# Softmax attention in a fused transformer kernel: score tiles of one sequence and two heads without masks, and the gate's weights as eight columns of the output projection

**Profiler page.** How to read it: one execution, slowest core, us unless ns; L and a number is a source line. 1 busy time by engine, 2 the same in 40 slices (tenths; PEclk the granted TensorE clock), 3 DMA queues, 4 the chain that set the end, 5 groups by cost and what they waited for, 6 DMA issues and landing times.

```text
span 668.6 us, 18421 instructions
## 1 busy us (share of the span) xinstructions
PE 626.4 (94%) x5450; PEld 539.6 (81%) x5450; DVE 480.8 (72%) x2159; ACT 380.0 (57%) x973; POOL 411.5 (62%) x714
## 2 busy tenths in 40 slices
PE   8999999968999989999988999999789999999993
PEld 5889999936778669999985787878567886999993
DVE  2676776767999878998861434333799998798984
ACT  2586776747888536566514333331578874556661
POOL 5465668955488764888852122230547887577896
PEclk9999999998999999999998999999999999999998
DMA  5871001160122362333231000001411222433320
GB/s 136 305 257 34 17 17 34 40 212 18 32 82 82 87 199 82 96 92 88 60 116 31 21 22 17 24 16 32 128 33 61 77 89 85 128 84 91 92 80 23
DMA packets 57946, 53.81 MB, mean 80 GB/s; under 512 B 7708, under 2 KB 52165, under 8 KB 57533
## 3 DMA queue, kind: packets, MB, share of 16 engines
q1 hardware_dynamic: 51050, 36.19, 19.0%
q0 software_dynamic: 5568, 12.96, 5.6%
q10 hardware_dynamic: 1234, 3.55, 1.4%
HBM read 31.33 MB, written 19.83 MB: 77 GB/s over the span
## 4 chain that ended last, share of the span: by engine, by line
PE 61%; DVE 16%; POOL 8%; issue 7%; ACT 3%; DMA 2%; DVEq 1%; SPq 0%; POOLq 0%; ACTq 0%
PE bank L1608 9%; PE wide L1619 6%; PE wide L1794 5%; PE wide L1767 4%; PE wide L619 4%; PE bank L1780 4%; POOL sorted_dram L1509 3%; PE bank L1619 3%; POOL rstd L1495 3%; PE wide L155 2%; PE wide L636 2%; PE wide L663 2%; PE bank L672 2%; PE wide L485 2%; DVE stats L537 2%
## 5 line engine op out<-in xcount | busy, mean ns | idle before, releaser
L1608 PE MATMUL bank<-zt,late 128*128 128x128 f32 x624 | 84.7, 277 | 2.2 <-DVE hid_f L1670 2.2
L1509 POOL DMA_INDIRECT sorted_dram<-rows_e,pos x64 | 66.1, 1033 | 23.8 <-issue 15.9
L1608 PEld LDWEIGHTS bank<-zt,late 128*128 128x128 f32 x624 | 76.5, 192 | 4.1 <-DVE hid_f L1670 3.6
L1551 POOL TENSOR_TENSOR rstd<-var_e,half_neg 128x1 f32<-128x1 f32 x78 | 60.8, 779 | 16.5 <-DVE var_e L1679 14.3
L1631 ACT ACTIVATE late<-we 128x512 f32 x80 | 50.5, 631 | 23.6 <-PE bank L1608 19.4
L1619 PE MATMUL wide<-late,hid_f 128*128 128x128 f32 x416 | 55.1, 275 | 0.0
L1746 POOL TENSOR_TENSOR var_m<-mvs,eps 128x2 f32<-128x2 f32 x16 | 3.1, 194 | 79.0 <-DVE mvs L1847 79.0
L1619 PEld LDWEIGHTS wide<-late,hid_f 128*128 128x128 f32 x416 | 50.6, 192 | 0.1
L1558 POOL DMA_INDIRECT out<-xout,dest x39 | 40.6, 1042 | 11.0 <-issue 10.8
L1851 DVE COPY late<-wide 128x1024 f32<-128x1024 f32 x16 | 19.6, 1224 | 38.3 <-PE wide L1794 38.3
L1558 POOL DMA_INDIRECT x_dram<-xout,dest x39 | 40.4, 1037 | 8.7 <-issue 8.6
(11 more groups left out here) (298 smaller groups left out, 1942.1 us busy)
## 6 DMA issues: line engine op xcount, KB each, us to landing
rows_e<-sorted_dram SPq DMA_DIRECT2D x78, 128.5 KB, 2.1
xa<-x_dram SPq DMA_DIRECT2D x9, 640.0 KB, 5.7
we<-L_ffn_W SPq DMA_DIRECT2D x16, 256.0 KB
x_dram<-xout SPq DMA_DIRECT2D x32, 128.0 KB, 1.8
early<-late SPq DMA_DIRECT2D x128, 32.0 KB
sorted_dram<-L_attn_a_x ACTq DMA_DIRECT2D x2, 1028.0 KB
rows_e<-L_ffn_b SPq DMA_DIRECT2D x1, 1024.0 KB
hid_f<-L_ffn_b ACTq DMA_DIRECT2D x1, 1024.0 KB
```

The source lines that it names most:

```text
L1509: nc.gpsimd.indirect_dma_start(sorted_dram[n][:, :], bass.IndirectOffsetOnAxis(ap=pos[:, p % 3, t:t + 1], axis=0), pay[:, p % PAYS, t, :], ...
L1551: nc.gpsimd.tensor_tensor(rstd[:, s % 3, 0:1], var_e[:, s % 3, :], half_neg[:, 0:1], ALU.pow).then_inc(g["rstd"], 1)
L1608: last = nc.tensor.matmul(to[:, (m % 2) * P:(m % 2 + 1) * P], we_t[:, c1, m * P:(m + 1) * P], zt[:, c1, 0, 0:P], start=True, stop=True)
```

**Timings so far.**

| what | value |
| --- | --- |
| time, median of 3 runs (lowest, highest) | 672.33 us (670.96, 673.49) |
| the profiled execution's own time | 670.38 us |
| its span | 668.6 us |
| mean granted TensorE clock | 0.988 of full speed |
| busy share of the span: PE, DVE, ACT, POOL | 94%, 72%, 57%, 62% |

**Task.**

```python
# x: (16, 256, 128) float32; D = 128, H = 4 heads of 32, E = 8 experts
def _mha(x, Wqkv, bqkv, Wo, bo):          # attention over the 16 positions of one of 256 columns
    S, B, _ = x.shape
    qkv = x @ Wqkv.T + bqkv
    q, k, v = jnp.split(qkv, 3, axis=-1)
    to_heads = lambda t: t.reshape(S, B, H, hd).transpose(1, 2, 0, 3)
    q, k, v = (to_heads(q), to_heads(k), to_heads(v))
    scores = jnp.einsum('bhqd,bhkd->bhqk', q, k) * (1.0 / np.sqrt(hd))
    att = jax.nn.softmax(scores, axis=-1)
    o = jnp.einsum('bhqk,bhkd->bhqd', att, v)
    return o.transpose(2, 0, 1, 3).reshape(S, B, D) @ Wo.T + bo

def _moe(x, Wg, W1, b1, W2, b2):
    logits = xf @ Wg.T
    idx = jnp.argmax(logits, axis=-1)     # each row goes to one expert
    ...                                   # relu(xf @ W1[e] + b1[e]) @ W2[e] + b2[e]

y = _layer_norm(x + _mha(x, ...), g1, be1)
z = _layer_norm(y + _moe(y, ...), g2, be2)
```

**Patch.** The scores are now made by sixteen products for a pair, each for one sequence: its 16 queries stand there twice, once with the rows of the odd heads and once with those of the even heads zeroed by a scale for each partition (`odd_even`), and meet the sequence's 16 keys in two copies, one with heads 0 and 1 and one with heads 2 and 3, in a cleared buffer. A row of the result belongs to one head of a pair of heads and holds only keys of its own sequence, 16 for each group in place of 32. VectorE reads the scores without masks, straight from PSUM, for the maximum and for the subtraction, and writes the probabilities into one half of each 32 columns of a cleared buffer (`own_half`). Score tiles alternate between two PSUM banks. VectorE's masked copy of keys and ScalarE's two copies of 32 partitions become two copies of 64 partitions on ScalarE, which also copies the queries twice.

The gate's product with its weights is folded ahead of time into eight more columns of the output projection, 136 columns in place of 128, for the attention part and for the residual part. What follows of the layer norm is a factor for each row (`rstd`) and a constant, applied by two operations of VectorE on 16 columns. The transposes of the normalised rows, their copy and the gate's own products are gone. The variance and mean steps move from GpSimd to VectorE for all pairs. The cut diff:

```diff
+        wfo_raw = sb("wfo_raw", [P, D])
+        w_or = sb("w_or", [P, 2, D + E])
+        wf_o, rf0 = w_or[:, 0, :], w_or[:, 1, :]
+        fold_c, fold_o = sb("fold_c", [P, P]), sb("fold_o", [P, P])
...
-                           hat(E, fold_f[:, :], wg_t[:, :], None, wg[:, :], after=N_A + 3)]
+                           hat(D, centre[:, :], ident[:, :], row_f[:, 3 * D:], rf0[:, 0:D]),
+                           dict(width=2 * E, after=N_A + 3, dst=wg[:, :],
+                                parts=[(0, E, [(fold_c[:, :], wg_t[:, :])]),
+                                       (E, E, [(col[:, 3:4].to_broadcast([P, P]), wg_t[:, :])])]),
+                           dict(width=2 * E, after=N_A + 6, dst=w_or[:, :, D:],
+                                parts=[(0, E, [(wfo_raw[:, :], wg[:, 0:E])]), (E, E, [(fold_o[:, :], wg[:, 0:E])])])]
...
+        def own_half(c):
+
+            first = p_x[:, c, 0, 0, :]
+            return bass.AP(first.tensor, first.offset, [list(first.ap[0]), [64, HM], [48, 2], [1, 16]])
...
-            TT, QV, KB, SB, WO, AV, GB, RB = (bank[k] for k in range(8))
+            o, ob = n * PAIRS, n * M_BODIES
+
+            TT, QV, KB, WO, AV, RB = (bank[k] for k in (0, 1, 2, 4, 5, 7))
+            SB = bank[3], bank[6]
+            WOW = D + E
+
+            def scores(p):
+
+                return SB[p % 2][:, 0:2 * HM * 16].rearrange("p (g k) -> p g k", k=16)
+
+            def rows(p):
+
+                return WO[:, 0:2 * WOW].rearrange("p (t w) -> p t w", t=2)
...
-                    if has(7):
-                        p = i - 7
-                        if i == PAIRS + 6:
-                            spin(pe, AV, 1)
-                        pe.wait_ge(g["zt1"], o + p + 1)
-                        after(pe, g["gate_read"], o + p)
-                        for t in range(2):
-                            last = nc.tensor.matmul(GB[:, t * E:(t + 1) * E], zg_t[:, p % 3, t * P:(t + 1) * P], wg[:, :],
-                                                    start=True, stop=True)
-                        last.then_inc(g["gate"], 1)
...
-                            nc.tensor.matmul(WO[:, cut], att_t[:, p % 3, cut], wf_o[:, :], start=True, stop=False)
-                            last = nc.tensor.matmul(WO[:, cut], zt_m[:, p % 6, cut], rf0[:, :], start=False, stop=True)
+                            nc.tensor.matmul(rows(p)[:, t, :], att_t[:, p % 3, cut], wf_o, start=True, stop=False)
+                            last = nc.tensor.matmul(rows(p)[:, t, :], zt_m[:, p % 6, cut], rf0, start=False, stop=True)
...
-                        pe.wait_ge(g["kd"], o + p + 1)
-                        after(pe, g["own"], 2 * (o + p))
+                        after(pe, g["centred"], o + p - 1)
+                        groups = scores(p).rearrange("p (t a h) k -> p t h a k", t=2, h=2)
                         for t in range(2):
-                            for q in range(4):
-                                at = t * P + 32 * q
-                                last = nc.tensor.matmul(SB[32 * q:32 * q + 32, t * P:(t + 1) * P], q_s[:, c, at:at + 32],
-                                                        k_x[:, c, :, at:at + 32], start=True, stop=True)
+                            for h in range(2):
+                                for j in range(4):
+                                    at = t * P + 32 * j + 16 * h
+                                    last = nc.tensor.matmul(groups[32 * j:32 * j + 32, t, h, :, :], q_x[:, c, at // 16, :, :].rearrange("p s q -> p (s q)"),
+                                                            k_x[:, c, :, at:at + 16], start=True, stop=True)
...
-                        for t in range(2):
-                            last = nc.tensor.transpose(TT[:, 256 + t * P:256 + (t + 1) * P], pay[:, p % PAYS, t, 0:D], ident[:, :])
-                        last.then_inc(g["turned1"], 1)
...
-                        nc.scalar.activation(q_s[:, c, :], QV[:, 0:256], ACT.Copy, scale=DM ** -0.5).then_inc(g["q"], 1)
+                        for h in range(2):
+                            last = nc.scalar.activation(q_x[:, c, :, h, :], QV[:, 0:256].rearrange("p (b q) -> p b q", q=16), ACT.Copy, scale=odd_even[:, h:h + 1])
+                        last.then_inc(g["q"], 1)
...
-                        nc.scalar.activation(tmp[:, p % 3, :, :].rearrange("p t d -> p (t d)"), WO[:, 0:256],
-                                             ACT.Copy).then_inc(g["wo_kept"], 1)
+                        after(act, g["logit"], 2 * (o + p - 2))
+                        nc.scalar.activation(rows_w[:, p % 3, :, :], rows(p), ACT.Copy).then_inc(g["wo_kept"], 1)
...
-                    if has(7):
-                        p = i - 7
-                        act.wait_ge(g["turned1"], o + p + 1)
-                        after(act, g["gate"], o + p - 2)
-                        nc.scalar.activation(zg_t[:, p % 3, :], TT[:, 256:512], ACT.Copy, bias=HAT).then_inc(g["zt1"], 1)
...
-                            rows_h = slice(DM * h, DM * (h + 1))
-                            last = nc.scalar.activation(k_x[rows_h, c, h, :], KB[rows_h, 0:256], ACT.Copy)
+                            rows_h = slice(2 * DM * h, 2 * DM * (h + 1))
+                            last = nc.scalar.activation(k_x[rows_h, c, h, :], KB[rows_h, 0:256], ACT.Copy, scale=DM ** -0.5)
...
-                    if has(8):
-                        c = (i - 8) % 3
-                        dve.wait_ge(g["sum"], 3 * (o + i - 8) + 2)
-                        nc.vector.tensor_tensor(inv2[:, c, :, :], inv[:, c, :].unsqueeze(2).to_broadcast([P, 2 * HM, 2]),
-                                                pmask[:, :].unsqueeze(1).to_broadcast([P, 2 * HM, 2]),
-                                                ALU.mult).then_inc(g["sum"], 1)
...
-                        nc.vector.tensor_scalar_mul(s16[:, p % 3, :, :], scores[:, :, 0, :], pmask[:, 0:1]).then_inc(g["own"], 1)
+                        nc.vector.tensor_reduce(out=mx[:, c, :], in_=scores(p), axis=AX.X, op=ALU.max).then_inc(g["max"], 1)
                     if has(8):
                         p, c = i - 8, (i - 8) % 3
-                        dve.wait_ge(g["sum"], 3 * (o + p) + 3)
-                        nc.vector.tensor_tensor(p_x[:, c, :, :, :],
-                                                s16[:, c, :, :].unsqueeze(2).to_broadcast([P, 2 * HM, 2, 16]),
-                                                inv2[:, c, :, :].unsqueeze(3).to_broadcast([P, 2 * HM, 2, 16]),
-                                                ALU.mult).then_inc(g["prob"], 1)
+                        if p == 0:
+                            dve.wait_ge(k_cleared, n + 1)
+                        dve.wait_ge(g["sum"], 2 * (o + p) + 2)
+                        after(dve, g["p_c"], o + p - 2)
+                        nc.vector.tensor_tensor(own_half(c), s16[:, c, :, :].rearrange("p (a h) k -> p a h k", h=2),
+                                                inv[:, c, :].rearrange("p (a h) -> p a h", h=2).unsqueeze(3)
+                                                .to_broadcast([P, HM, 2, 16]), ALU.mult).then_inc(g["prob"], 1)
                     if has(7):
                         p, c = i - 7, (i - 7) % 3
-                        dve.wait_ge(g["own"], 2 * (o + p) + 1)
-                        nc.vector.scalar_tensor_tensor(out=s16[:, c, :, :], in0=scores[:, :, 1, :], scalar=pmask[:, 1:2],
-                                                       in1=s16[:, c, :, :], op0=ALU.mult, op1=ALU.add).then_inc(g["own"], 1)
-                    if has(11):
-                        p, c = i - 11, (i - 11) % 3
-                        dve.wait_ge(g["stats1"], o + p + 1)
-                        after(dve, g["step"], os_ + min(p + 7, MEANS_BY_DVE + 9))
-                        if p >= MEANS_BY_DVE:
-                            after(dve, g["rstd"], ob + p + 7)
-                            after(dve, g["shift"], ob + p + 7)
-                        for k in (2, 3):
-                            last = nc.vector.bn_aggr(mvs[:, c, k, :], stats[:, c, k, :])
-                        if p < MEANS_BY_DVE:
-                            last.then_inc(g["agg1"], 1)
-                        else:
-                            last.then_inc(g["agg0"], 1)
-                            dve.wait_ge(g["agg0"], oa + PAIRS + p - MEANS_BY_DVE + 1)
-                            nc.vector.tensor_scalar_add(var_m[:, c, 2:4], mvs[:, c, 2:4, 1], EPS)
-                            nc.vector.tensor_scalar_mul(nmean[:, c, 2:4], mvs[:, c, 2:4, 0], -1.0).then_inc(g["agg1"], 1)
-                    if has(7):
-                        p, c = i - 7, (i - 7) % 3
-                        dve.wait_ge(g["own"], 2 * (o + p) + 2)
-                        nc.vector.tensor_reduce(out=mx[:, c, :], in_=s16[:, c, :, :], axis=AX.X, op=ALU.max).then_inc(g["max"], 1)
...
-                        nc.vector.tensor_tensor(s16[:, c, :, :], s16[:, c, :, :], mx[:, c, :].unsqueeze(2).to_broadcast([P, 2 * HM, 16]),
```

(101 more changed lines are left out.)

77 lines of the change are left out of this document (28 added, 49 removed).

**Estimate beforehand.** VectorE, then GpSimd, were taken to bound the attention blocks; 12 steps times about 0.5 us is 6 us, with the shorter gate way 7 us a block, 14 us for two: 658 us forecast, range 648 to 668.

**Effect.** Run time went down by 2.4%.

The kernel after takes 656.02 us (655.18 to 657.55, four runs) against 672.91 us before (670.96 to 673.95, four runs): a ratio of 0.9755, 95% interval 0.9725 to 0.9785, or 16.9 us less. The profiled execution took 655.18 us, with a span of 653.5 us; that of before took 670.38 us (668.6). The prediction was 658 us, 648 to 668.

What follows compares the result with a forecast made beforehand.

Steps and rivals of the forecast that it cites:

- twelve full steps: In each attention block's filled stretch, half at 5.0 to 5.1 us and half at 4.83, each about 0.5 us shorter: 6 us.
- the pace would go from VectorE to GpSimd: Attention blocks: VectorE falls from 5.0 to near 4.0 us a pair, GpSimd from 4.83 to about 4.4 and sets the pace.
- about even: TensorE in the attention blocks: dropped transposes and gate products against 32 narrow score passes for 16 wide ones, no net change.
- ScalarE, wrong in size: Attention blocks: ScalarE stays at about 4.0 us a pair, a second copy of the queries replacing the gate's copy.
- VectorE, wrong in size: Attention blocks: VectorE loses about 1.5 us a pair and takes on some 0.5 us, net about 1 us less.
- The ends of the blocks: Where GpSimd's scatters set the pace: little change, with a little gained from a shorter way to the gate.
- The strongest way to the other side: Attention blocks: narrow score products cost TensorE 1 us a pair more and an rstd-to-gate loop stalls it: 676 us; slower, chance 0.05.

**Why the prediction was right, and in which steps it was wrong.**

**The cause of the outcome.** Before the change three engines had no room in the attention blocks, each at close to 5 us for a pair of tiles: VectorE was busy 14.64 of 15 us; GpSimd's steps took 4.83 us (4.9 to 5.15 while rstd has four columns); and TensorE needed 5.08 us when nothing else held it. The chain of waits of before ran through VectorE and then GpSimd; TensorE stood just behind. The change takes work from all three, and the step falls to GpSimd's new 4.70 and 4.37 us. No part does it alone. On the kernel before, VectorE relieved of the masks and the key copy gave 7.1 us; GpSimd relieved of its variance and mean steps, by giving them to the full VectorE, cost 12.2 us; both together gave 10.6 us and stopped at TensorE's 5.08 us; the full change gave 16.9 us. On the kernel after, with the two steps given back to GpSimd 8.3 us of gain were left; with TensorE's old work for the gate (0.66 us) added, 5.7 us; with VectorE's old three operations (1.37 us) added, the kernel was 24.5 us slower than before the change. In the fifteen steps of the two blocks alone, free of what else differs between executions, the full change gave 12.2 us, both reliefs without TensorE's 6.3, the one with GpSimd's steps given back 6.0, and the one with TensorE's gate work added 4.6. Not tried alone was the second bank for the score tiles; with one bank TensorE ran without a gap in the kernel with both reliefs, so the bank held nothing there.

**The total and the place.** 14 us of gain were forecast and 16.9 measured, 658 against 656.02 us. For the filled stretch the prediction counted twelve full steps, 0.5 us shorter each at a new pace of 4.4 to 4.5 us, 6 us a block. Those twelve steps went from 4.99 and 5.02 us on average to 4.56 in both blocks, which is 5.1 and 5.6 us; the three short steps beside them bring the fifteen to 5.9 and 6.4 us. The new pace was taken from the step with two columns of rstd, 4.83 less 0.46 us, and came out there (4.37); with four columns it is 4.70. That the pace would go from VectorE to GpSimd was right: the chain of waits after runs through rstd, the addition and the scatters, and putting the two steps back on GpSimd lengthened its steps by 0.3 us.

**TensorE, wrong.** The prediction called TensorE's change "about even" and gave the engine no part in the sum. The profile of before had TensorE busy 14.96 and 15.00 of 15 us. Since ends of products are modelled, such a number is no proof, but it is a question, and it was not asked. The starts of the score products in the timeline of before answer it, here 5.08 us apart:

```profile
212.81 0.64 PE L1200 MATMUL bank<-early,late 128*32 128x128 f32 x16
...
217.89 0.64 PE L1200 MATMUL bank<-early,late 128*32 128x128 f32 x16
```

It is the same step, 5.07 or 5.08 us, that held the kernel before once VectorE was relieved. The relief was real: the transposes (0.22 us) and the gate's products (0.44 us) are gone, and the narrow score products are cheaper, not dearer. In the groups of TensorE by shape (busy us, mean ns | idle before), first the kernel before (its L1200), then the one after (L1215):

```profile
L1200 PE MATMUL bank<-early,late 128*32 128x128 f32 x96 | 3.9, 279 | 0.0
```

```profile
L1215 PE MATMUL bank<-early,late 128*32 128x32 f32 x96 | 1.4, 199 | 0.0
L1215 PE MATMUL wide<-early,late 128*32 128x32 f32 x96 | 1.4, 199 | 0.0
```

Both are six pairs: 0.65 us a pair with 16 passes of 128 columns, 0.47 us with 32 passes of 32 columns. TensorE's body falls from 5.08 us to about 4.2 (4.87 us with the old gate work put back, less its 0.66). Without this the gain would have been smaller: 10.6 us where VectorE and GpSimd were relieved and TensorE kept all of its work, 5.7 us where TensorE had its gate work beside the narrow products and the rest of the change. The total came out close partly by luck: the prediction subtracted GpSimd's steps as if nothing stood behind them, and only TensorE's relief, which it had put at nothing, made that so.

**ScalarE, wrong in size.** It was to stay at about 4.0 us a pair; it was busy up to 14.63 of 15 us after the change, at 4.70 us a step about 4.6 us. The second copy of the queries did replace the gate's copy, but the copies of queries cost more each. The kernel before, then after (372 against 471 ns):

```profile
L1265 ACT ACTIVATE late<-bank 128x256 f32<-128x256 f32 x6 | 2.2, 372 | 0.3 <-PE bank L1150 0.3
```

```profile
L1270 ACT ACTIVATE late<-bank,odd_even 128x256 f32<-128x256 f32 x14 | 5.8, 471 | 0.4 <-PE bank L1171 0.3
```

ScalarE wasn't on the chain in the steps with scatters but it was in the first ones, at 3.15 us each, where the kernel before with only VectorE relieved took 2.87. Whether the stride of the written operand or the scale read per partition makes the copy longer was not tried. Other rows of the kernel after point at the scale: ScalarE's operations on 128x128 elements last 487 ns with a scale and a bias for each partition and 301 ns without.

**VectorE, wrong in size.** The relief was put at 1 us a pair, net. By busy time it was 14.64 / 15 x 5.1 - 13.74 / 15 x 4.70, or about 0.7 us. The four operations that it took on were put at 0.5 us; they last 0.24, 0.20, 0.15 and 0.17 us on average, 0.76 us in all. And a small copy that was there before went from 0.27 to 0.53 us on average between 165 and 195 us (see the last section). It cost nothing in the steps with scatters, since VectorE no longer set the pace there.

**The ends of the blocks.** They were to change little, with 1 us a block for the shorter way to the gate. Together with the start they gave 3.9 us in the first block and 1.3 us in the second, 5.2 us against 2 us forecast. The 2.3 us lost outside of the blocks were not foreseen, so that some of the excess and this loss cancel in the total.

**The strongest way to the other side** was 676 us, by narrow products that cost TensorE 1 us more and a stall of a new loop over rstd and VectorE's gate. Narrow products got cheaper. A loop exists, from GpSimd's rstd over ScalarE's normalised rows and its next copy to VectorE's statistics and back. Before the scatters begin it is longer than GpSimd's own work: there rstd starts 4.58 us apart (173.11 and 177.69 us) and waits 2.6 us each time for VectorE's means. With the scatters GpSimd's own 4.70 and 4.37 us took over. With VectorE's old three operations on it, the loop took 6.02 us a pair, and eight steps of 6.0 to 6.4 us passed before VectorE alone set 5.63.

**What to carry to other kernels.**

In a pipeline where every engine takes one stage of each item, write down each engine's time for one item, TensorE's too, by adding up the pieces between its waits, before trusting that an engine is "about even": the gain of relieving one engine ends at the next, and here three stood within some 5% of each other. Moving work from one full engine to another full one loses (12.2 us here); the same move wins once the receiver has been relieved (3.5 us here, from 7.1 to 10.6 us of gain). Busy time of TensorE that reads 15.00 of 15 may be true.

**What the runs showed of the hardware that was not expected.**

**Narrow products in four column groups are cheap.** Thirty-two passes of 32 columns, each with a weight load of its own, followed each other in 0.39 us (from 211.47 to 211.86 in the timeline, at a granted clock of 1.00), 12 ns from one to the next; they go in turn to four groups of 32 output rows. The Trainium skill, "TensorE: Matmul & The Clock Gate", section "Wait — 56ns, not 53.3ns?", states that start to start never drops below about 25 ns however few the columns. By that figure the 32 passes would take 0.8 us, an estimate; the trace of this case shows half of it, and the measurement decides for products spread over column groups.

```profile
211.15 0.40 PE L1203 MATMUL wide<-w_or,zt 128*128 128x136 f32 x2
211.47 0.46 PE L1215 MATMUL bank<-early,late 128*32 128x32 f32 x32
211.86 0.70 PE L1221 MATMUL bank<-zt,wf_qkv 128*128 128x256 f32 x2
```

**A tiny copy on VectorE ends only with GpSimd's addition beside it.** In the timeline of the kernel after:

```profile
183.79 0.16 DVE L1429 COPY rows_e<-token 128x2 uint32<-128x2 uint32 x1
...
193.53 0.73 POOL L1476 TENSOR_TENSOR rows_e<-xa,b2f 128x256 f32<-128x256 f32 x1
193.55 0.73 DVE L1429 COPY rows_e<-token 128x2 uint32<-128x2 uint32 x1
...
202.59 0.73 POOL L1476 TENSOR_TENSOR rows_e<-xa,b2f 128x256 f32<-128x256 f32 x1
202.82 0.53 DVE L1429 COPY rows_e<-token 128x2 uint32<-128x2 uint32 x1
```

The copy moves two numbers a partition and takes 0.16 us when it falls beside another operation of GpSimd (at 183.79 us, beside rstd). Here it ends with GpSimd's addition, whether it started 0.02 or 0.23 us after it. The Trainium skill, "GPSIMD Engine Reference", section "1. Specifications", states that GpSimd's way to SBUF is shared with VectorE, with contention for VectorE's instructions in a two-port mode or with two inputs in SBUF. The trace agrees that VectorE is held, here by 0.4 to 0.6 us a time; which of the conditions on the page applies to this copy was not tried.
